# Second layernorm of a Mamba-like block: mean and variance moved from ScalarE to VectorE

## The chip, the cores and the metric

The kernel runs on one core of a Trainium2 chip. The metric is the device time of one execution in microseconds (us); less is better.

## What is computed

The input is x of 4 batches by 1024 tokens by 256 features. Three terms are added:

```
xn  = layernorm(x)                                   # first layernorm, no gain
out = x + ssm_block(xn) + ffn(xn)

ssm_block(xn):                                       # 512 inner channels, 16 states
    x_inner, z = split(xn @ W_in.T)                  # 2 x 512 channels
    x_conv = silu(conv4(x_inner) + conv_b)           # 4 taps along the tokens
    h[t]   = 0.95 * h[t-1] + x_conv[t]               # scan along the tokens
    y      = h * (s_C @ exp(B_log).T) * silu(z)      # s_C = second half of x_conv @ W_x.T
    r      = xn + y @ W_out.T
    return layernorm(r) * ln_g + ln_b                # second layernorm, eps 1e-5

ffn(xn): block-wise fp6 rounding of xn and of the weight, then xd @ wd.T + bias
```

The change is in the second layernorm. For each token it needs minus the mean of r, called nmu2, and the variance plus eps, called ve2.

## The kernel before, in words

**Tiles.** A batch is 8 token tiles of 128 tokens. Tiles 0 to 3 are half 0, tiles 4 to 7 are half 1. r of a batch lies in `rs`, the sum of x, the ffn product and later the finished output lies in `fx` (both 128 partitions x 8 tiles x 256, fp32, in SBUF). The scalars of a token (`rsum`, `nmu2`, `ssq`, `ve2`, `rstd2`, `nmr2`) are one fp32 per partition and tile, so a half of them is a 128x4 array of neighbouring elements.

**Order of the work.** Every engine has its own list of operations, `step(s)`, written out by hand. In step s the operations for `prev` (batch s-1), `here` (batch s) and `nxt` (batch s+1) are interleaved. Steps -1, 0, 3 and 4 are written out; steps 1 and 2 are two turns of a loop. An engine runs its list strictly in order, so an operation that waits holds everything behind it on its engine. The decorator `of_half` leaves out half 1 of the last batch, which is handled in two pairs of tiles (4 and 5, 6 and 7) behind step 4.

**The second layernorm before the change**, for half g of batch b:

1. TensorE's `out_tile(b, t)` (L831 to L860) fills one of two PSUM banks. VectorE's `take` (L1057) makes r of the tile and its sum over the features (L1063, `r_done`), and then x plus the ffn product (L1066, `obank_free`). `out_tile(t+2)` waits for that bank. The first `take` of a half also waits until that half of the batch before has been stored.
2. ScalarE's `squares` (L656): four times `square` (L662), which waits for `r_done` of its own tile only, and computes the square of (sum - 256 r) with its sum over the features (L667, `sq_done`). Then `moments` (L670) makes nmu2 from the sum (L672) and ve2 from the squares (L674), each one small operation on 128x4.
3. GpSimd's `rstd_2` (L435) waits for both, raises ve2 to the power -1/2 (L439) and multiplies by nmu2 (L441, `nmr2_ready`).
4. ScalarE's `norm_2` (L690) normalises the four tiles (L693). GpSimd's `scale_g` (L452) multiplies by the gain (L460). VectorE's `finish` (L1070, L1079) adds r to `fx`, and SyncE's queue stores the half (L349).

For the pairs of the last batch the same is done by `squares_pair` (L677), `rstd_2_pair` (L443, L447 and L449), then one tile on ScalarE (`norm_2_pair`, L686) and one on VectorE (L1189), and on VectorE the gain (L1194) and the sum (L1197), in `finish_pair` (L1185).

**Other operations that the steps name.** On GpSimd: `conv_tap0` (L401, last tap of the convolution), `gate` (L409, h times silu(z)), `rstd_1` (L387 power, L392, L394, for the first layernorm), `y_low` (L418) and `dequantise` (L431). On VectorE: `conv_tap2` and `conv_tap1` (L999), `scan` (L1028), `token_stats` (L936), `aggregate` (L944), `mean_var` (L951 and L952), `block_max` (L961), `block_scale` (L969), `block_inverse` (L975), `quantise` (L982), `xn_low` (L988), `xd_low` (L994), `s_low` (L1034), `y_product` (L1041) and `y_low` (L1048). On ScalarE: `normalise` (L590), `xn_high` (L598), `silu_z` (L634), `silu_x` (L639), `s_high` (L646) and `taps` (L623, L627). The three steps that hold a `prev` and a `here` are 1, 2 and 3.

**Order around the change.** VectorE in a step: scan 1, take 3 of `prev`, scan 2, token_stats, aggregate, quantise 0, mean_var, quantise 1, s_low, take 4, scan 3, y_product 0 to 2, ..., take 7, y_product 3, xd_low 0, block_max 1, block_scale 0, xd_low 1, y_low 3, finish half 0 of `prev`, block_inverse 0, conv_tap2 0 of `nxt`, conv_tap1 0, block_scale 1, take 0 of `here`. ScalarE: silu_x 3, squares of half 0, silu_z 2, s_high, normalise 0, silu_z 3, normalise 1, norm_2 half 0, xn_high, ..., y_high 3, taps 0 of `nxt`, squares of half 1, taps 1, norm_2 half 1, silu_x 0, taps 2. GpSimd: conv_tap0 2 and 3, gate 1, rstd_1 half 0, gate 2, rstd_1 half 1, rstd_2 half 0, dequantise 0, gate 3, scale_g half 0, dequantise 1, y_low 0 to 2, rstd_2 half 1, conv_tap0 0 of `nxt`, scale_g half 1, conv_tap0 1, gate 0.

Of the kernel before, what the change touches and what calls it, by code (L numbers as in the profile page):

```python
# [44 lines left out]
LN_EPS = 1e-5  # L45
# [16 lines left out]
def build(nc, x, w_in, conv_w, conv_b, w_x, b_log, w_out, ln_g, ln_b, ffn_w, ffn_b, out):  # L62
# [13 lines left out]
    with ExitStack() as ctx:  # L76
# [6 lines left out]
        def sem(name):  # L83
            return ctx.enter_context(nc.semaphore(name))
# [287 lines left out]
        def _(pool):  # L372
# [61 lines left out]
            @of_half  # L434
            def rstd_2(b, g):  # L435
                cols = tiles(g)
                wait(pool, nmu2_ready, 2 * b + g + 1)
                wait(pool, ve2_ready, 2 * b + g + 1)
                pool.tensor_tensor(rstd2[:, cols], ve2[:, cols], minus_half[:, 0:HT], ALU.pow).then_inc(rstd2_ready, 1)  # L439
                wait(pool, rstd2_ready, 2 * b + g + 1)  # L440
                pool.tensor_tensor(nmr2[:, cols], nmu2[:, cols], rstd2[:, cols], ALU.mult).then_inc(nmr2_ready, 1)  # L441

            def rstd_2_pair(i):  # L443
                cols = PAIRS[i]
                pool.wait_ge(nmu2_ready, pair_count(i))
                pool.wait_ge(ve2_ready, pair_count(i))
                pool.tensor_tensor(rstd2[:, cols], ve2[:, cols], minus_half[:, 0:2], ALU.pow).then_inc(rstd2_ready, 1)  # L447
                pool.wait_ge(rstd2_ready, pair_count(i))
                pool.tensor_tensor(nmr2[:, cols], nmu2[:, cols], rstd2[:, cols], ALU.mult).then_inc(nmr2_ready, 1)  # L449
# [83 lines left out]
        def _(act):  # L533
# [121 lines left out]
            @of_half  # L655
            def squares(b, g):  # L656

                for t in range(g * HT, (g + 1) * HT):
                    square(b, t)
                moments(b, tiles(g))  # L660

            def square(b, t):  # L662

                wait(act, r_done, NT * b + t + 1)
                if t >= 2:
                    wait(act, sq_done, NT * b + t - 1)
                act.activation(sq_out[:, t % 2, :], rs[:, t, :], ACT.Square, bias=rsum[:, t:t + 1], scale=-float(DM),  # L667
                               accum_out=ssq[:, t:t + 1]).then_inc(sq_done, 1)

            def moments(b, cols):  # L670

                act.activation(nmu2[:, cols], rsum[:, cols], ACT.Copy, scale=-1.0 / DM).then_inc(nmu2_ready, 1)  # L672
                wait(act, sq_done, NT * b + cols.stop)
                act.activation(ve2[:, cols], ssq[:, cols], ACT.Copy, scale=1.0 / DM ** 3,  # L674
                               bias=LN_EPS).then_inc(ve2_ready, 1)

            def squares_pair(i):  # L677
                for t in range(PAIRS[i].start, PAIRS[i].stop):
                    square(LAST, t)
                moments(LAST, PAIRS[i])  # L680

            def norm_2_pair(i):

                t = PAIRS[i].start
                act.wait_ge(nmr2_ready, pair_count(i))
                act.activation(rs[:, t, :], rs[:, t, :], ACT.Identity, bias=nmr2[:, t:t + 1],  # L686
                               scale=rstd2[:, t:t + 1]).then_inc(pair_norm_act, 1)

# [231 lines left out]
        def _(dve):  # L920
# [136 lines left out]
            def take(b, t):  # L1057
                if t % HT == 0:
# [65 lines left out]
            def step(s):  # L1124
# [58 lines left out]
            every_step(dve, step)  # L1183

            def finish_pair(i):  # L1185
                cols = PAIRS[i]
                t = cols.stop - 1
                dve.wait_ge(nmr2_ready, pair_count(i))
                dve.tensor_scalar(rs[:, t, :], rs[:, t, :], rstd2[:, t:t + 1], nmr2[:, t:t + 1],  # L1189
                                  ALU.mult, ALU.add).then_inc(pair_norm_dve, 1)  # L1190

                dve.wait_ge(pair_norm_dve, i + 1)
                dve.wait_ge(pair_norm_act, i + 1)
                dve.tensor_tensor(rs[:, cols, :], rs[:, cols, :],  # L1194
                                  g_row[:, :].unsqueeze(1).broadcast_to([P, 2, DM]), ALU.mult).then_inc(pair_scaled, 1)
                dve.wait_ge(pair_scaled, i + 1)
                dve.tensor_tensor(fx[:, cols, :], fx[:, cols, :], rs[:, cols, :], ALU.add).then_inc(pair_done, 1)  # L1197

            take(LAST, PAIRS[1].start)
            take(LAST, PAIRS[1].start + 1)  # L1200
            finish_pair(0)
            finish_half(LAST, 0)
            finish_pair(1)


# [29 lines left out]
```

## Time and profile before

| what | value |
|---|---|
| median of 3 runs | 267.0 us (266.34 to 268.03) |
| the profiled execution, its own time | 267.0 us |
| its span, first to last instruction | 265.1 us |
| mean granted TensorE clock | 0.950 of full speed |
| one turn of the loop (from the scan of chunk 2 in step 1 to that in step 2) | 58.06 us (93.49 to 151.55) |

The span is what the views of the trace show; 1.9 us of the execution's own time lie around it. A timeline row says when an instruction started, how long it took, its engine and line, and in square brackets how long its engine sat idle before it and who released it. A duration contains any time in which the instruction had been started but could not get at its operands.

### The profile page before, as it was taken

How to read it: one execution, taken by the hardware profiler on the slowest of the kernel's cores; microseconds unless marked ns; L12 is line 12 of the kernel's file. 1: busy time of each engine (PE TensorE's matmuls, PEld its weight loads, DVE VectorE, ACT ScalarE, POOL GpSimd, SP SyncE). 2: the span in 40 equal slices, each digit the busy share in tenths (PEclk: the TensorE clock that was granted, in tenths of full speed). 3: DMA queues.
4: the chain of work that ended last, by engine and by line, in shares of the span. 5: the costliest groups of instructions: out<-in, count | busy, mean ns of one | idle time of the engine just before them, and what ended most of it. 6: DMA issues, size and time to landing. Idle time of an engine off the chain costs nothing.

```text
span 265.1 us, 3798 instructions
## 1 busy us (share of the span) xinstructions
PE 216.9 (82%) x1252; PEld 181.2 (68%) x1252; DVE 226.8 (86%) x335; ACT 159.8 (60%) x258; POOL 202.3 (76%) x127
## 2 busy tenths in 40 slices
PE   0369957788999999869999878799999998576970
PEld 0348735357898957768988746688988587476960
DVE  4899999998999799588899999589999999784355
ACT  2798573468843656728976174838957443763450
POOL 1427999999738699979496899968597989983152
PEclk9999997979999999979999999979999999959995
DMA  7955000000000000005202000000202000002204
GB/s 237 280 187 157 1 2 0 0 1 0 0 2 1 2 0 1 2 0 159 79 2 79 0 0 0 0 0 0 79 0 79 0 2 0 0 0 83 79 0 158
DMA packets 10773, 11.12 MB, mean 42 GB/s; under 512 B 648, under 2 KB 10120, under 8 KB 10760
## 3 DMA queue, kind: packets, MB, share of 16 engines
q1 hardware_dynamic: 9488, 9.96, 11.5%
q10 hardware_dynamic: 1272, 0.99, 1.4%
q8 instruction: 7, 0.11, 0.2%
q14 instruction: 6, 0.05, 0.1%
HBM read 6.76 MB, written 4.19 MB: 41 GB/s over the span
## 4 chain that ended last, share of the span: by engine, by line
POOL 31%; DVE 19%; PE 18%; issue 16%; ACT 10%; DMA 4%; POOLq 1%; DVEq 0%; ACTq 0%; SPq 0%
POOL hy L409 10%; POOL xc L401 7%; POOL rstd_now L387 4%; DVE hy L1028 4%; DVE xc L999 4%; PE slot L756 3%; DMA y<-fx 3%; PE obank L852 2%; PE obank L859 2%; PE obank L851 2%; PE slot L760 2%; PE slot L762 2%; PE slot L761 2%; ACT xn L590 2%; DVE fx L1079 2%
## 5 line engine op out<-in xcount | busy, mean ns | idle before, releaser
L760 PE MATMUL slot<-xn_hi,w_in_lo 128*128 128x512 f32 x128 | 53.1, 415 | 6.6 <-ACT sz L634 3.7
L401 POOL TENSOR_TENSOR xc<-xc,tap 128x1021 f32<-128x1021 f32 x16 | 46.1, 2883 | 14.8 <-DVE xc L999 14.8
L761 PE MATMUL slot<-xn_lo,w_in_hi 128*128 128x512 f32 x128 | 51.9, 406 | 0.0
L762 PE MATMUL slot<-xn_hi,w_in_hi 128*128 128x512 f32 x128 | 51.8, 405 | 0.0
L409 POOL TENSOR_TENSOR hy<-hy,sz 128x1024 f32<-128x1024 f32 x16 | 48.9, 3058 | 1.3 <-ACT sz L634 1.3
L1028 DVE TENSOR_TENSOR_SCAN hy<-decay,xc 128x1024 f32<-128x1024 f32 x16 | 45.4, 2840 | 0.6 <-ACT xc L639 0.6
L999 DVE SCALAR_TENSOR_TENSOR xc<-slot,cw,xc 128x1023 f32<-128x1023 f32 (+1 forms) x32 | 40.2, 1264 | 1.8 <-ACT tap L627 1.3
L760 PEld LDWEIGHTS slot<-xn_hi,w_in_lo 128*128 128x128 f32 x128 | 24.9, 195 | 17.3 <-ACT sz L634 4.6
L852 PE MATMUL obank<-w_out_hi,y_hi 128*128 128x256 f32 x128 | 34.1, 296 | 0.0
L851 PE MATMUL obank<-w_out_lo,y_hi 128*128 128x256 f32 x128 | 34.0, 293 | 0.0
L639 ACT ACTIVATE xc<-xc 128x1024 f32<-128x1024 f32 x16 | 17.0, 1061 | 24.6 <-POOL xc L401 24.6
L418 POOL TENSOR_TENSOR y_lo<-hy,y_hi 128x1024 fp32r<-128x1024 f32 x11 | 27.1, 2493 | 4.5 <-ACT y_hi L653 4.5
L1063 DVE SCALAR_TENSOR_TENSOR rs<-x_in,rstd,obank 128x256 f32<-128x256 f32 x32 | 15.0, 469 | 17.7 <-PE obank L859 12.4
L762 PEld LDWEIGHTS slot<-xn_hi,w_in_hi 128*128 128x128 f32 x128 | 24.8, 194 | 6.0
L761 PEld LDWEIGHTS slot<-xn_lo,w_in_hi 128*128 128x128 f32 x128 | 24.8, 194 | 5.0
L623 ACT ACTIVATE xc<-slot,cb,cw 128x1024 f32<-128x1024 f32 x16 | 19.2, 1202 | 12.3 <-PE slot L762 12.3
L590 ACT ACTIVATE xn<-x_in,nmr,rstd 128x256 f32<-128x256 f32 (+1 forms) x32 | 16.6, 590 | 16.3 <-POOL rstd L394 16.3
L851 PEld LDWEIGHTS obank<-w_out_lo,y_hi 128*128 128x128 f32 x128 | 25.8, 202 | 0.0
L852 PEld LDWEIGHTS obank<-w_out_hi,y_hi 128*128 128x128 f32 x128 | 25.7, 201 | 0.0
L653 ACT ACTIVATE y_hi<-hy 128x1024 fp32r<-128x1024 f32 x16 | 16.4, 1051 | 13.5 <-PE obank L859 13.5
L634 ACT ACTIVATE sz<-slot 128x1024 f32<-128x1024 f32 x16 | 16.4, 1025 | 11.4 <-POOL hy L409 11.1
L859 PE MATMUL obank<-w_out_hi,y_lo 128*128 128x256 f32 x128 | 21.8, 295 | 0.0
(105 smaller groups left out, 529.1 us busy)
## 6 DMA issues: line engine op xcount, KB each, us to landing
y<-fx SPq DMA_DIRECT2D x7, 512.0 KB, 2.9
x_in<-L_attn_x SPq DMA_DIRECT2D x3, 1024.0 KB, 5.6
x_in<-L_attn_x SPq DMA_DIRECT2D x2, 512.0 KB, 4.0
rs<-L_attn_W_in SPq DMA_DIRECT2D x2, 512.0 KB, 9.0
fx<-L_attn_W_out SPq DMA_DIRECT2D x1, 512.0 KB, 12.4
y<-fx SPq DMA_DIRECT2D x2, 256.0 KB, 2.1
fx<-L_ffn_weight ACTq DMA_DIRECT2D x1, 256.0 KB, 6.7
xc<-L_attn_B_log ACTq DMA_DIRECT2D x1, 256.0 KB
```

The lines of the kernel that those rows point to most:

```text
L401: pool.tensor_tensor(xc[:, c, TAPS - 1:], xc[:, c, TAPS - 1:], tap0[:, c % 2, 0:n], ALU.add).then_inc(conv_ready, 1)
L409: pool.tensor_tensor(hy[:, c, :], hy[:, c, :], sz[:, :], ALU.mult).then_inc(hsz_ready, 1)
L418: pool.tensor_tensor(y_lo[:, c, :], hy[:, c, :], y_hi[:, c, :].bitcast(F32), ALU.subtract).then_inc(ylo_pool, 1)
L590: act.activation(xn[:, t, :], x_in[:, b % XS, t, :], ACT.Identity, bias=nmr1[:, t:t + 1], scale=rstd1[:, b % XS, t:t + 1]).then_inc(xn_rea ...
L760: pe.matmul(dst, w_lo, m_hi, start=first, stop=False)
L761: pe.matmul(dst, w_hi, m_lo, start=False, stop=False)
L762: return pe.matmul(dst, w_hi, m_hi, start=False, stop=last)
L851: pe.matmul(bank[:, 0:DM], y_hi[:, c, tok], w_out_lo[:, c, :], start=c == 0, stop=False)
L852: pe.matmul(bank[:, 0:DM], y_hi[:, c, tok], w_out_hi[:, c, :], start=False, stop=False)
L859: mm = pe.matmul(bank[:, 0:DM], y_lo[:, c, tok], w_out_hi[:, c, :], start=False, stop=c == NCH - 1)
L999: dve.scalar_tensor_tensor(xc[:, c, back:], slot[SLOT_X[c]][:, 0:SEQ - back], cw[:, c, k:k + 1], xc[:, c, back:], ALU.mult, ALU.add).then_ ...
L1028: dve.tensor_tensor_scan(hy[:, c, :], decay[:, 0:1].broadcast_to([P, SEQ]), xc[:, c, :], 0.0, ALU.mult, ALU.add).then_inc(scan_done, 1)
```

## The change

`moments` goes from ScalarE. Its two operations are made by VectorE, as `mean_2` and `var_2` (`mean_2_pair` and `var_2_pair` for the pairs), at places written into VectorE's list. The squares are now of (r + nmu2), so that each square needs nmu2 of its whole half, where it needed only its own tile's sum. GpSimd's `rstd_2` waits for ve2 alone. The two semaphores of the pairs' normalisation are replaced by `norm_ready`.

```diff
 # GpSimd: rstd_2 and rstd_2_pair
-                wait(pool, nmu2_ready, 2 * b + g + 1)
                 wait(pool, ve2_ready, 2 * b + g + 1)
...
-                pool.wait_ge(nmu2_ready, pair_count(i))
                 pool.wait_ge(ve2_ready, pair_count(i))
 # ScalarE
             def squares(b, g):
+                wait(act, nmu2_ready, 2 * b + g + 1)
                 for t in range(g * HT, (g + 1) * HT):
-                    square(b, t)
-                moments(b, tiles(g))
-
-            def square(b, t):
-                wait(act, r_done, NT * b + t + 1)
-                if t >= 2:
-                    wait(act, sq_done, NT * b + t - 1)
-                act.activation(sq_out[:, t % 2, :], rs[:, t, :], ACT.Square, bias=rsum[:, t:t + 1], scale=-float(DM),
-                               accum_out=ssq[:, t:t + 1]).then_inc(sq_done, 1)
-
-            def moments(b, cols):
-                act.activation(nmu2[:, cols], rsum[:, cols], ACT.Copy, scale=-1.0 / DM).then_inc(nmu2_ready, 1)
-                wait(act, sq_done, NT * b + cols.stop)
-                act.activation(ve2[:, cols], ssq[:, cols], ACT.Copy, scale=1.0 / DM ** 3,
-                               bias=LN_EPS).then_inc(ve2_ready, 1)
+                    if t >= 2:
+                        wait(act, sq_done, NT * b + t - 1)
+                    act.activation(sq_out[:, t % 2, :], rs[:, t, :], ACT.Square, bias=nmu2[:, t:t + 1],
+                                   accum_out=ssq[:, t:t + 1]).then_inc(sq_done, 1)
 
             def squares_pair(i):
+                act.wait_ge(nmu2_ready, pair_count(i))
                 for t in range(PAIRS[i].start, PAIRS[i].stop):
-                    square(LAST, t)
-                moments(LAST, PAIRS[i])
+                    act.wait_ge(sq_done, NT * LAST + t - 1)
+                    act.activation(sq_out[:, t % 2, :], rs[:, t, :], ACT.Square, bias=nmu2[:, t:t + 1],
+                                   accum_out=ssq[:, t:t + 1]).then_inc(sq_done, 1)
 # VectorE
+            @of_half
+            def mean_2(b, g):
+                cols = tiles(g)
+                wait(dve, r_done, NT * b + HT * (g + 1))
+                dve.tensor_scalar(nmu2[:, cols], rsum[:, cols], -1.0 / DM, None, ALU.mult).then_inc(nmu2_ready, 1)
+
+            @of_half
+            def var_2(b, g):
+                cols = tiles(g)
+                wait(dve, sq_done, NT * b + HT * (g + 1))
+                dve.tensor_scalar(ve2[:, cols], ssq[:, cols], 1.0 / DM, LN_EPS, ALU.mult, ALU.add).then_inc(ve2_ready, 1)
 # VectorE: step
                 scan(here, 2)
+                mean_2(prev, 0)
                 token_stats(nxt, 1)
...
                 s_low(here)
+                var_2(prev, 0)
                 take_tile(prev, 4)
...
                 xd_low(here, 0)
+                mean_2(prev, 1)
                 block_max(nxt, 1)
...
                 conv_tap2(nxt, 0)
+                var_2(prev, 1)
                 conv_tap1(nxt, 0)
 # VectorE: behind the last step (mean_2_pair and var_2_pair are the same operations on 128x2)
+            mean_2_pair(0)
             take(LAST, PAIRS[1].start)
+            var_2_pair(0)
             take(LAST, PAIRS[1].start + 1)
+            mean_2_pair(1)
             finish_pair(0)
+            var_2_pair(1)
             finish_half(LAST, 0)
             finish_pair(1)
 # norm_2_pair (ScalarE) and finish_pair (VectorE): both now count into norm_ready, and the gain waits for
+                dve.wait_ge(norm_ready, NT * LAST + cols.stop)
```

## Rows read from the trace of the kernel before

**Rows 1.** The page: busy time of each engine, share of the span, instructions.
```profile
PE 216.9 (82%) x1252; PEld 181.2 (68%) x1252; DVE 226.8 (86%) x335; ACT 159.8 (60%) x258; POOL 202.3 (76%) x127
```

**Rows 2.** The page: chain that ended last, share of the span by engine.
```profile
POOL 31%; DVE 19%; PE 18%; issue 16%; ACT 10%; DMA 4%; POOLq 1%; DVEq 0%; ACTq 0%; SPq 0%
```

**Rows 3.** Groups by line: shapes, count, busy us, mean ns, idle before.
```profile
L667 ACT ACTIVATE sq_out<-rs,rsum 128x256 bf16<-128x256 f32 x32 | 15.9, 499 | 7.5 <-DVE rs L1063 7.4
...
L674 ACT ACTIVATE ve<-ssq 128x4 f32<-128x4 f32 (+1 forms) x9 | 1.8, 205 | 0.0
L672 ACT ACTIVATE nmu<-rsum 128x4 f32<-128x4 f32 (+1 forms) x9 | 1.7, 191 | 0.0
...
L951 DVE TENSOR_SCALAR nm<-mv 128x4 f32<-128x4 f32 x8 | 1.3, 160 | 0.1
```

**Rows 4.** Timeline, VectorE, second half of step 2: start, us, instruction.
```profile
181.78 0.72 DVE L969 TENSOR_SCALAR s<-amax 128x32 f32<-128x32 f32 x1
182.53 1.22 DVE L994 TENSOR_TENSOR xd_lo<-slot,xd_hi 128x1024 fp32r<-128x1024 f32 x1
183.67 2.23 DVE L1048 TENSOR_TENSOR y_lo<-hy,y_hi 128x1024 fp32r<-128x1024 f32 x1
185.83 1.21 DVE L1079 TENSOR_TENSOR fx<-fx,rs 128x1024 f32<-128x1024 f32 x1
...
189.64 0.17 DVE L969 TENSOR_SCALAR s<-amax 128x32 f32<-128x32 f32 x1
190.42 0.48 DVE L1063 SCALAR_TENSOR_TENSOR rs<-x_in,rstd,obank 128x256 f32<-128x256 f32 x1 [0.61 <-DMA y<-fx]
```

**Rows 5.** Timeline, GpSimd, the same stretch.
```profile
177.70 7.13 POOL L418 TENSOR_TENSOR y_lo<-hy,y_hi 128x1024 fp32r<-128x1024 f32 x3 [2.27 <-ACT y_hi L653]
187.88 1.01 POOL L439 TENSOR_TENSOR rstd<-ve,minus_half 128x4 f32<-128x4 f32 x1 [3.06 <-ACT ve L674]
...
189.80 2.00 POOL L401 TENSOR_TENSOR xc<-xc,tap 128x1021 f32<-128x1021 f32 x1 [0.64 <-DVE xc L999]
```

**Rows 6.** Timeline, VectorE, first half of step 2.
```profile
151.55 3.30 DVE L1028 TENSOR_TENSOR_SCAN hy<-decay,xc 128x1024 f32<-128x1024 f32 x1
...
161.18 2.90 DVE L1028 TENSOR_TENSOR_SCAN hy<-decay,xc 128x1024 f32<-128x1024 f32 x1
...
170.77 1.22 DVE L988 TENSOR_TENSOR xn_lo<-slot,xn_hi 128x1024 fp32r<-128x1024 f32 x1 [3.31 <-ACT xn_hi L598]
```

**Rows 7.** Timeline, GpSimd, first half of step 2.
```profile
152.66 4.38 POOL L409 TENSOR_TENSOR hy<-hy,sz 128x1024 f32<-128x1024 f32 x1
...
159.54 2.40 POOL L409 TENSOR_TENSOR hy<-hy,sz 128x1024 f32<-128x1024 f32 x1
161.88 3.00 POOL L387 TENSOR_TENSOR rstd_now<-ve,minus_half 128x4 f32<-128x4 f32 x1
```

**Rows 8.** Timeline, ScalarE, first half of step 2.
```profile
157.13 1.03 ACT L634 ACTIVATE sz<-slot 128x1024 f32<-128x1024 f32 x1 [1.13 <-POOL hy L409]
...
165.78 2.08 ACT L590 ACTIVATE xn<-x_in,nmr,rstd 128x256 f32 x4 [2.71 <-POOL rstd L394]
```

**Rows 9.** Timeline, VectorE, the end of the kernel.
```profile
249.82 0.48 DVE L1063 SCALAR_TENSOR_TENSOR rs<-x_in,rstd,obank 128x256 f32<-128x256 f32 x1 [1.52 <-PE obank L859]
...
256.57 0.48 DVE L1063 SCALAR_TENSOR_TENSOR rs<-x_in,rstd,obank 128x256 f32<-128x256 f32 x1 [1.45 <-PE obank L859]
...
259.08 1.22 DVE L1079 TENSOR_TENSOR fx<-fx,rs 128x1024 f32<-128x1024 f32 x1
...
261.81 0.69 DVE L1197 TENSOR_TENSOR fx<-fx,rs 128x512 f32<-128x512 f32 x1
```

**Rows 10.** Timeline, GpSimd, the end of the kernel.
```profile
254.66 2.39 POOL L460 TENSOR_TENSOR rs<-rs,g_row 128x1024 f32<-128x1024 f32 x1
258.07 0.92 POOL L447 TENSOR_TENSOR rstd<-ve,minus_half 128x2 f32<-128x2 f32 x1 [1.01 <-ACT ve L674]
259.07 1.28 POOL L449 TENSOR_TENSOR nmr<-nmu,rstd 128x2 f32<-128x2 f32 x1
```

More of the change, by code:

```diff
@@ L253, in build @@
         pair_done = sem("pair_done")
-        pair_norm_act = sem("pair_norm_act")
-        pair_norm_dve = sem("pair_norm_dve")
         NPOOL = len(YLO_POOL)
@@ L686, in norm_2_pair @@
                 act.activation(rs[:, t, :], rs[:, t, :], ACT.Identity, bias=nmr2[:, t:t + 1],
-                               scale=rstd2[:, t:t + 1]).then_inc(pair_norm_act, 1)
+                               scale=rstd2[:, t:t + 1]).then_inc(norm_ready, 1)
             @of_half
@@ L1183, in _, with mean_2_pair, var_2_pair @@
             every_step(dve, step)
+            def mean_2_pair(i):
+                cols = PAIRS[i]
+                dve.wait_ge(r_done, NT * LAST + cols.stop)
+                dve.tensor_scalar(nmu2[:, cols], rsum[:, cols], -1.0 / DM, None, ALU.mult).then_inc(nmu2_ready, 1)
+            def var_2_pair(i):
+                cols = PAIRS[i]
+                dve.wait_ge(sq_done, NT * LAST + cols.stop)
+                dve.tensor_scalar(ve2[:, cols], ssq[:, cols], 1.0 / DM, LN_EPS, ALU.mult, ALU.add).then_inc(ve2_ready, 1)
             def finish_pair(i):
@@ L1189, in finish_pair @@
                 dve.tensor_scalar(rs[:, t, :], rs[:, t, :], rstd2[:, t:t + 1], nmr2[:, t:t + 1],
-                                  ALU.mult, ALU.add).then_inc(pair_norm_dve, 1)
-                dve.wait_ge(pair_norm_dve, i + 1)
-                dve.wait_ge(pair_norm_act, i + 1)
+                                  ALU.mult, ALU.add).then_inc(norm_ready, 1)
+                dve.wait_ge(norm_ready, NT * LAST + cols.stop)
                 dve.tensor_tensor(rs[:, cols, :], rs[:, cols, :],
```

## The prediction

> **What bounds the kernel now.** I read the page first. No engine is full: VectorE is busy for 86% of the span, TensorE 82%, GpSimd 76%, ScalarE 60% [rows 1]. The chain that ended last is spread too: GpSimd 31%, VectorE 19%, TensorE 18%, ScalarE 10% [rows 2]. So an operation on ScalarE is worth little, and one on VectorE is worth what it delays. The groups by line then give the prices of what moves [rows 3], and the timelines of the three engines, laid beside each other, show where each moved operation would stand [rows 4 to 10].
>
> Those timelines show something that decides this case: **VectorE and GpSimd hold each other up**. A block_scale (L969, a tensor_scalar on 128x32 neighbouring fp32 elements) takes 0.17 us at 189.64, when GpSimd is idle, but 0.72 us at 181.78 [rows 4]. GpSimd was then in the middle of three subtractions of 7.13/3 = 2.38 us from 177.70; the second ended at 177.70 + 4.76 = 182.46, and L969 ended at 182.50 [rows 5]. It waited for the end of one GpSimd instruction. Scans do the same: the scan of chunk 2 takes 3.30 us from 151.55 and ends at 154.85; the gate that GpSimd had started at 152.66 takes 4.38 us and ends at 157.04, 2.2 after the scan [rows 6, 7]. The two take turns, and who waits goes next. What reads PSUM doesn't wait: L994 keeps 1.22 us beside L418 [rows 4, 5].
>
> **The change, part by part.** The sum is made against the profiled execution: span 265.1, own time 267.0, the median of the runs shown.
>
> *ScalarE loses* nine pairs of small operations, 191 and 205 ns [rows 3], started some 0.13 apart: 0.3 us per half. ScalarE mostly waits for others, so I count 0. The squares cost the same with nmu2 as bias (499 ns, four in 2.0 us).
>
> *GpSimd's dropped wait* costs and gives nothing: nmu2 is there before ve2 in both kernels. The same goes for the pairs' merged semaphores: the count in norm_ready is reached by the same last instruction.
>
> *VectorE gains* nine pairs of tensor_scalars on 128x4 or 128x2. Nothing of this size on neighbouring elements stands in the trace. From below: L951, 128x4 with every second element read, mean 160 ns [rows 3], and the next instruction starts 0.07 after it. From above: L969, which waits for the GpSimd instruction in progress, up to 4.4 us of it if that is itself being held [rows 4, 7]. I take L969's behaviour, since the new operations read and write neighbouring fp32 in SBUF as it does, and none of the eight L951 shows a wait that it had to make: they fall where GpSimd is idle, at the end of an instruction or in a power operation. The Trainium skill has a rule that speaks for this ("SBUF — State Buffer", Who interferes with whom): a tensor_scalar in a two-port mode and a GpSimd instruction exclude each other for a whole instruction, and "VectorE: DVE Perf Modes" (Mode 2×_2P) asks for an even outermost count, which 4 and 2 are. By that rule the time is the forecast; with the price of L951 it is the first rival.
>
> Now each place, for step 2; step 1 has the same pattern.
>
> 1. *mean_2, half 0* stands behind the scan that ends at 154.85. The gate is waiting there and goes first, to 157.04; mean_2 is done at 157.2. ScalarE's squares of half 0, which in this kernel are over before 157.13, run from 157.2 to 159.2, and silu_z 2 behind them starts 2.1 late (157.13 [rows 8]), so gate 2 could start at 160.3, not at 159.54. VectorE meanwhile does token_stats (1.4), aggregate and quantise 0 late; quantise 1 then has the port to 161.2, and gate 2 runs from there, 161.2 to 163.5, against an end of 161.94 [rows 7]: 1.5 late.
> 2. *var_2, half 0*, behind s_low, meets gate 2 and waits to 163.5. So scan 3 goes from about 164.4 to 166.6 instead of 161.18 to 164.08 [rows 6]. But this gives something back: rstd_1 of half 1 took 3.00 us at 161.88 because scan 3 held it; free it takes 1.01, as L439 does [rows 5, 7]. It ends at 164.5 instead of 164.88, and normalise 1 (165.78 [rows 8]) isn't late. The delayed rstd_2 makes norm_2 and xn_high 0.2 to 0.4 late. Net 0.2 us per step; bounds -2.0 (the whole power time comes back and VectorE's idle time behind y_product 2 covers the rest) and +1.5 (nothing comes back).
> 3. *mean_2, half 1*, behind xd_low 0, is issued at 180.7 and waits for the second subtraction to 182.5. GpSimd starts the third, to 184.9. block_max runs 182.5 to 183.7; block_scale, which waited 0.55 before, now waits for the third, to 185.0. xd_low 1 starts at 185.0 instead of 182.53 [rows 4], and TensorE's x_half 2 waits for it. y_low 3 finds GpSimd idle (1.2 instead of 2.23) and ends at 187.4 instead of 185.90; finish and the store are 1.4 late, and take 0 of the next half, which waits for the store (0.61 of idle [rows 4]), as well.
> 4. *var_2, half 1*, behind conv_tap2: its squares are done, no wait. But ve2, ready at 187.8 for the power at 187.88, now comes at 190.0, because VectorE reaches it so late: rstd_2 190.2, conv_tap0 about 191.4 instead of 189.80 [rows 5], norm_2 and scale_g 1.9 late. Scan 0 then waits for scale_g, and finish 1 for conv_tap0: 2.1 late on VectorE, which works without a break from there into the next half.
>
> So half 1 costs 2.1 us in steps 1 and 2. In step 3 there is no nxt: no block_scale to be caught twice and no scan 0. mean_2 there waits for y_low on GpSimd, and the delay of take 5 by var_2 half 0 comes on top; I get 1.4 us from the same working (bounds 0 and 2.8, one GpSimd instruction and one small one).
>
> 5. *The tail.* In step 4 mean_2 and var_2 of half 0 stand ahead of take 4. All four squares now come after take 3: ve2 is 1.7 us late, and take 4 starts at 250.6 instead of 249.82 [rows 9]. Tiles come every (256.57 - 249.82)/3 = 2.25 us, so the bank is back at 251.5, while TensorE ends tile 5 some 0.3 ahead of its take at 252.07: hidden by 0.2. But scale_g moves from 254.66 to about 256.3 and ends at 258.7 [rows 10]. mean_2_pair(1), issued behind take 7 at 257.3, waits for it to 258.8. Only then can either square of the last pair start (done 259.8), where one was done and the other ran at 257.1. On VectorE finish_pair(0) (0.4 + 0.7 + 0.7) comes before var_2_pair(1), which is so done at 260.7. Right behind is finish_half, 1.22 us with two SBUF inputs; it gets the port before the power, as it did before the product, whose 1.28 at 259.07 ends with it [rows 9, 10]. Power and product (0.7 + 0.2) end at 262.75 against 260.35: 2.4 us. Bounds 1.0 (finish_half doesn't win the port, 1.2 off) and 3.2 (take 4's cover fails and TensorE ends 0.8 later).
>
> **Sum.** 2 x 0.2 + 2 x 2.1 + 1.4 + 2.4 = 8.4 us, so 267.0 + 8.4 = 275.4 us.
>
> **Rivals.**
>
> *A. The small operations don't wait* for GpSimd. For it: L951 and its price; eight L951 at 160 ns on average [rows 3]. Against: L969 whenever GpSimd was busy. Then half 0 costs 0 (mean_2 at 154.9, squares 155.0 to 157.0, just before silu_z 2), half 1 some 0.2 (small operations, var_2 0.85 after the old ve2 and hidden behind taps and the store's wait), and the tail 1.9: L1194 must still wait for scale_g to 258.7, and var_2_pair(1) still stands behind it and before finish_half. 267.0 + 3 x 0.2 + 1.9 = 269.5 us.
>
> *B. Nothing comes back in half 0.* Gate 2's 1.5 us stay, since VectorE's y_products are 2.6 late and TensorE's transposes and out_tile 6 with them. For it: VectorE leads that chain. Against: it idles 3.31 us behind them [rows 6]. 275.4 + 3 x 1.3 = 279.3 us.
>
> *C. Faster.* The power of rstd_1 runs free of scan 3. If VectorE's 3.31 us of idle time ahead of xn_low [rows 6] takes the rest, xn_high comes up to 2.0 us earlier in steps 1 and 2, and as much again in step 3, where rstd_2 is the one freed: -6.0. It wins only if half 1's second wait doesn't occur (block_scale slips in before the third subtraction), leaving 0.2 per step, so 267.0 - 6.0 + 0.6 + 2.4 = 264.0 us. It decides from the point where what comes back in half 0 exceeds what half 1 and the tail cost. Against: norm_2 of half 0 stands before xn_high on ScalarE and waits for a power that is later than now.
>
> **Chances.** Forecast 0.60, A 0.24, B 0.11, C 0.05. The forecast's own bounds: half 0 and the tail by -1.4 to +0.8, step 3 by 1.4 either way, half 1 by 0.6 a turn. The range runs from 269.0, which takes in A, to 279.0, just short of B. A measurement of this kernel tells about 1% (2.7 us) from no change. C is faster; A lies at the bound, and I count most of it as same; with the rest slower: 0.04, 0.22, 0.74.
>
> **What would show it.** In the changed kernel's timeline of VectorE, mean_2 of half 0 should end with gate 1 on GpSimd, about 2.2 us after its scan, and mean_2 of half 1 with one of the three y_low; squares of half 0 should start 3.5 us after silu_x 3; rstd_1 of half 1 should take 1 us, not 3; the turn of the loop should be about 2.3 us longer than 58.06. At the end, mean_2_pair(1) should end with scale_g and the last power with finish_half. If all small operations take 0.16 us, it is A. If the mean_2 of half 1 waits but take 0 isn't late, the store was not what set it. The prediction is wrong if the turn is within 1 us of 58.06.

## The result

The changed kernel takes 273.53 us (median of 4 runs, 272.72 to 274.57) against 266.67 us (median of 4, 265.73 to 268.03). The ratio is 1.0268, with a 95% interval from 1.0221 to 1.0315: slower, 6.9 us where 8.4 were forecast.

The page of the changed kernel, first the busy time and then the chain by engine. In the changed kernel's file mean_2 is L1060 and var_2 L1066 (L1191 and L1196 for the pairs), the squares are L659 and L666, and the other lines have moved by at most thirteen: scan L1015, quantise L969, block_scale L956, xd_low L981, y_low L1035, finish L1078, take L1050, gate L407, rstd_1 L385, rstd_2 L436.

```profile
span 272.2 us, 3762 instructions
...
PE 217.7 (80%) x1252; PEld 180.9 (66%) x1252; DVE 236.1 (87%) x353; ACT 157.8 (58%) x240; POOL 198.4 (73%) x127
...
DVE 32%; PE 31%; issue 16%; ACT 11%; POOL 5%; DMA 2%; DVEq 1%; ACTq 0%; POOLq 0%; SPq 0%
```

Beside [rows 1] ScalarE is busy 2.0 us less and VectorE 9.3 us more, for eighteen operations that should take 0.16 us each, 2.9 us. The rest is waiting inside instructions. Beside [rows 2] VectorE's share of the chain has gone from 19% to 32%.

The timeline of VectorE in the changed kernel, first half of step 2, which answers to [rows 6]:

```profile
154.26 3.31 DVE L1015 TENSOR_TENSOR_SCAN hy<-decay,xc 128x1024 f32<-128x1024 f32 x1
...
157.49 2.28 DVE L1060 TENSOR_SCALAR nmu<-rsum 128x4 f32<-128x4 f32 x1
...
164.93 1.21 DVE L1066 TENSOR_SCALAR ve<-ssq 128x4 f32<-128x4 f32 x1
...
166.79 2.27 DVE L1015 TENSOR_TENSOR_SCAN hy<-decay,xc 128x1024 f32<-128x1024 f32 x1
...
174.51 1.23 DVE L975 TENSOR_TENSOR xn_lo<-slot,xn_hi 128x1024 fp32r<-128x1024 f32 x1 [2.07 <-ACT xn_hi L594]
```

GpSimd in the same stretch, which answers to [rows 7]:

```profile
155.38 4.36 POOL L407 TENSOR_TENSOR hy<-hy,sz 128x1024 f32<-128x1024 f32 x1
...
162.94 3.18 POOL L407 TENSOR_TENSOR hy<-hy,sz 128x1024 f32<-128x1024 f32 x1 [1.64 <-ACT sz L630]
166.07 1.01 POOL L385 TENSOR_TENSOR rstd_now<-ve,minus_half 128x4 f32<-128x4 f32 x1
167.30 1.76 POOL L390 TENSOR_TENSOR nmr<-nm,rstd_now 128x4 f32<-128x4 f32 x1 [0.22 <-POOL rstd_now L385]
```

ScalarE, which answers to [rows 8]:

```profile
159.81 0.51 ACT L659 ACTIVATE sq_out<-rs,nmu 128x256 bf16<-128x256 f32 x1 [3.30 <-DVE nmu L1060]
...
161.79 1.00 ACT L630 ACTIVATE sz<-slot 128x1024 f32<-128x1024 f32 x1
...
169.53 2.08 ACT L586 ACTIVATE xn<-x_in,nmr,rstd 128x256 f32 x4 [2.29 <-POOL rstd L392]
```

mean_2, four elements per partition, takes 2.28 us and ends at 159.77 with the gate (155.38 + 4.36 = 159.74). The squares start at 159.81, after 3.30 us in which ScalarE waits. var_2 takes 1.21 us, to the end of the next gate. The power of rstd_1 takes 1.01 us in place of 3.00, but the product behind it takes 1.76 in place of 0.20: it is now the one that the scan holds up. Everything here is 2.71 us (154.26 - 151.55) later by the clock of the trace; with that taken off, normalise 1 starts at 166.82 and not at 165.78 [rows 8], and xn_low at 171.80, not at 170.77 [rows 6].

Second half of step 2 on VectorE, answering to [rows 4], then GpSimd, answering to [rows 5]:

```profile
183.20 1.82 DVE L1060 TENSOR_SCALAR nmu<-rsum 128x4 f32<-128x4 f32 x1
...
186.07 1.31 DVE L956 TENSOR_SCALAR s<-amax 128x32 f32<-128x32 f32 x1
187.29 1.21 DVE L981 TENSOR_TENSOR xd_lo<-slot,xd_hi 128x1024 fp32r<-128x1024 f32 x1
...
192.06 0.15 DVE L1066 TENSOR_SCALAR ve<-ssq 128x4 f32<-128x4 f32 x1
...
194.16 0.48 DVE L1050 SCALAR_TENSOR_TENSOR rs<-x_in,rstd,obank 128x256 f32<-128x256 f32 x1 [0.62 <-PE obank L846]
```

```profile
180.24 7.10 POOL L416 TENSOR_TENSOR y_lo<-hy,y_hi 128x1024 fp32r<-128x1024 f32 x3 [1.05 <-ACT y_hi L649]
192.29 1.01 POOL L436 TENSOR_TENSOR rstd<-ve,minus_half 128x4 f32<-128x4 f32 x1 [4.95 <-DVE ve L1066]
```

mean_2 waits for the second subtraction (180.24 + 2 x 2.37 = 184.98), and block_scale now for the third (187.34). xd_low 1 starts at 187.29, 184.58 without the 2.71, against 182.53. TensorE shows what that does; its first matmul of x_half 2:

```profile
188.56 0.50 PE L747 MATMUL slot<-xn_hi,w_in_lo 128*128 128x512 f32 x1 [2.07 <-DVE xd_lo L981]
```

The end of the kernel on VectorE, answering to [rows 9], and on GpSimd, answering to [rows 10]:

```profile
261.50 0.48 DVE L1050 SCALAR_TENSOR_TENSOR rs<-x_in,rstd,obank 128x256 f32<-128x256 f32 x1 [1.20 <-PE obank L846]
...
262.25 1.42 DVE L1191 TENSOR_SCALAR nmu<-rsum 128x2 f32<-128x2 f32 x1
263.58 0.40 DVE L1202 TENSOR_SCALAR rs<-rs,rstd,nmr 128x256 f32<-128x256 f32 x1
...
265.35 0.16 DVE L1196 TENSOR_SCALAR ve<-ssq 128x2 f32<-128x2 f32 x1
265.42 1.22 DVE L1078 TENSOR_TENSOR fx<-fx,rs 128x1024 f32<-128x1024 f32 x1
...
268.85 0.69 DVE L1209 TENSOR_TENSOR fx<-fx,rs 128x512 f32<-128x512 f32 x1
```

```profile
261.30 2.34 POOL L456 TENSOR_TENSOR rs<-rs,g_row 128x1024 f32<-128x1024 f32 x1
265.59 1.60 POOL L443 TENSOR_TENSOR rstd<-ve,minus_half 128x2 f32<-128x2 f32 x1 [1.95 <-DVE ve L1196]
```

From take 7 to the end of the last sum it was 262.50 - 256.57 = 5.93 us; it is 269.54 - 261.50 = 8.04.

The starts of VectorE's instructions cut each run into stretches. This table is worked out from the timelines of all the kernels below, one execution of each; "to take 0" runs from the scan of chunk 2 to take 0, in steps 1 and 2, "step 3" from that scan in step 3 to take 7 of the last batch, "tail" from there to the end of the last sum.

| kernel | ratio (95% interval) | to take 0, steps 1, 2 | step 3 | tail |
|---|---|---|---|---|
| before | 1 | 38.94, 38.87 | 48.59 | 5.93 |
| changed | 1.0268 (1.0221 to 1.0315) | 41.37, 39.90 | 49.68 | 8.04 |
| e1 single elements | 1.0003 (0.9953 to 1.0053) | 37.73, 39.19 | 47.82 | 8.19 |
| e2 free squares | 1.0244 (1.0183 to 1.0304) | 39.96, 39.64 | 49.28 | 7.88 |
| e3 half 0 back | 1.0169 (1.0081 to 1.0257) | 41.85, 41.56 | 48.10 | 8.20 |
| e4 half 1 back | 1.0097 (1.0063 to 1.0131) | 38.79, 38.72 | 48.96 | 8.19 |
| e5 tail back | 1.0180 (1.0095 to 1.0264) | 40.16, 41.39 | 50.03 | 5.94 |
| e6 mean_2 moved | 1.0093 (1.0061 to 1.0125) | 38.87, 38.80 | 48.67 | 8.05 |
| e7 spaced sums | 1.0245 (1.0181 to 1.0309) | 39.95, 40.02 | 49.69 | 8.05 |
| e9 e1 and tail back | 0.9936 (0.9897 to 0.9975) | 39.23, 37.68 | 47.75 | 5.94 |
| e11 var_2 first | 1.0041 (0.9996 to 1.0086) | 39.01, 37.66 | 47.80 | 7.01 |

The stretch ahead of the table, in which none of these kernels differs, ends between 92.95 and 95.88 us, and from take 0 to the next scan the changed kernel takes 18.78 and 17.66 us against 19.12 and 17.56. The changed kernel's 7.1 us of longer span are 0.62 in that run-up, 2.43 + 1.03 to take 0, -0.24 from take 0 to the scan, 1.09 in step 3, 2.11 in the tail and 0.06 behind it.

The turn of the loop, by which the prediction wanted to be judged, is 41.37 + 18.78 = 60.15 us against 58.06: 2.09 us longer, where 2.3 were forecast. The next turn is 39.90 + 17.66 = 57.56 us against 38.87 + 17.56 = 56.43, only 1.13 longer. The experiments show what makes the two differ.

### The profile page after: what moved, and what is told of

The parts are those of the page before. It is cut to its first block, busy times and chain, and to the rows that moved or that the text cites. A ratio compares the mean times of both kernels' runs of the same rounds, so it can differ in the third digit from the quotient of the medians.

```text
span 272.2 us, 3762 instructions
## 1 busy us (share of the span) xinstructions
PE 217.7 (80%) x1252; PEld 180.9 (66%) x1252; DVE 236.1 (87%) x353; ACT 157.8 (58%) x240; POOL 198.4 (73%) x127
## 4 chain that ended last, share of the span: by engine, by line
DVE 32%; PE 31%; issue 16%; ACT 11%; POOL 5%; DMA 2%; DVEq 1%; ACTq 0%; POOLq 0%; SPq 0%
DVE hy L1015 6%; DVE xc L986 4%; DVE nmu L1060 4%; PE slot L747 4%; PE slot L749 4%; PE slot L748 4%; PE obank L839 3%; PE obank L838 3%; PE obank L846 3%; DVE hy L1028 3%; POOL hy L407 2%; ACT xn L586 2%; PE obank L749 2%; PE obank L747 2%; PE obank L748 2%
## 5 line engine op out<-in xcount | busy, mean ns | idle before, releaser
L747 PE MATMUL slot<-xn_hi,w_in_lo 128*128 128x512 f32 x128 | 54.9, 429 | 10.2 <-DVE xd_lo L981 4.1
L407 POOL TENSOR_TENSOR hy<-hy,sz 128x1024 f32<-128x1024 f32 x16 | 49.6, 3099 | 6.5 <-ACT sz L630 6.5
L749 PE MATMUL slot<-xn_hi,w_in_hi 128*128 128x512 f32 x128 | 53.2, 416 | 0.0
L748 PE MATMUL slot<-xn_lo,w_in_hi 128*128 128x512 f32 x128 | 53.2, 416 | 0.0
L1015 DVE TENSOR_TENSOR_SCAN hy<-decay,xc 128x1024 f32<-128x1024 f32 x16 | 44.0, 2756 | 0.0
L839 PE MATMUL obank<-w_out_hi,y_hi 128*128 128x256 f32 x128 | 32.8, 287 | 0.0
L838 PE MATMUL obank<-w_out_lo,y_hi 128*128 128x256 f32 x128 | 32.6, 285 | 0.0
L748 PEld LDWEIGHTS slot<-xn_lo,w_in_hi 128*128 128x128 f32 x128 | 25.8, 202 | 5.3
L1050 DVE SCALAR_TENSOR_TENSOR rs<-x_in,rstd,obank 128x256 f32<-128x256 f32 x32 | 15.1, 470 | 12.5 <-PE obank L846 9.5
L839 PEld LDWEIGHTS obank<-w_out_hi,y_hi 128*128 128x128 f32 x128 | 24.6, 192 | 0.0
L659 ACT ACTIVATE sq_out<-rs,nmu 128x256 bf16<-128x256 f32 x28 | 13.9, 500 | 17.9 <-DVE nmu L1060 17.9
L743 PE MATMUL slot<-ident,xn 128*128 128x128 f32 x64 | 10.3, 313 | 15.6 <-ACT xn L586 10.7
```

Of the source, the lines that this page charges most:

```text
L407: pool.tensor_tensor(hy[:, c, :], hy[:, c, :], sz[:, :], ALU.mult).then_inc(hsz_ready, 1)
L747: pe.matmul(dst, w_lo, m_hi, start=first, stop=False)
L748: pe.matmul(dst, w_hi, m_lo, start=False, stop=False)
L749: return pe.matmul(dst, w_hi, m_hi, start=False, stop=last)
L838: pe.matmul(bank[:, 0:DM], y_hi[:, c, tok], w_out_lo[:, c, :], start=c == 0, stop=False)
L839: pe.matmul(bank[:, 0:DM], y_hi[:, c, tok], w_out_hi[:, c, :], start=False, stop=False)
```

## The experiments

**e1: does the size of the small operation matter?** The same values, one tile at a time, so that each instruction has one element per partition.

```diff
-                dve.tensor_scalar(nmu2[:, cols], rsum[:, cols], -1.0 / DM, None, ALU.mult).then_inc(nmu2_ready, 1)
+                for t in range(cols.start, cols.stop):
+                    ins = dve.tensor_scalar(nmu2[:, t:t + 1], rsum[:, t:t + 1], -1.0 / DM, None, ALU.mult)
+                ins.then_inc(nmu2_ready, 1)
```
(and var_2 and the pairs likewise)

> As the changed kernel, but each mean_2 and var_2 is made by one tensor_scalar per tile, on one element per partition (33 more instructions on VectorE in all, 0.07 us apart). Theory P (the cost is that a small tensor_scalar on several neighbouring elements waits for the GpSimd instruction in progress): one element can't be spread over two ports, so none of them waits; mean_2 of half 0 is over within 0.4 us of its scan, the squares start right behind silu_x 3, and the time is that of rival A, 267.0 + 2.5 = 269.5 us, ratio 1.005 to 1.013. Rival S (any tensor_scalar takes the port, whatever its size): the first of the four waits as mean_2 did, 2.28 us, and the time stays at a ratio of 1.025 to 1.03. Rival D (the order itself costs, squares of a half behind one common nmu2 and var_2 ahead of takes, and the port little): again 1.02 or more, though no small operation is longer than 0.2 us.

Its groups by line (busy us, mean ns, idle before):

```profile
L1069 DVE TENSOR_SCALAR ve<-ssq 128x1 f32<-128x1 f32 x28 | 2.3, 139 | 2.1 <-ACT sq_out L659 2.1
L1061 DVE TENSOR_SCALAR nmu<-rsum 128x1 f32<-128x1 f32 x28 | 2.2, 138 | 0.0
```

None of the 64 (there are 64 small operations now, in place of 18) waits, and the ratio is 1.0003 (medians 268.26 and 266.91 us, 0.5% apart). Theory P holds in its mechanism, and S and D fall; its time, 269.5 us or a ratio of 1.005 to 1.013, was too high. What goes is the loop's loss: the two stretches to take 0 are 1.2 us shorter and 0.3 longer than before the change and step 3 is 0.8 shorter, while the tail hardly moved, 8.19 us. So the tail's loss is not mean_2_pair(1)'s wait:

```profile
256.29 0.21 DVE L1196 TENSOR_SCALAR nmu<-rsum 128x1 f32<-128x1 f32 x2
256.41 1.71 DVE L1210 TENSOR_SCALAR rs<-rs,rstd,nmr 128x256 f32<-128x256 f32 x1
...
259.49 0.21 DVE L1203 TENSOR_SCALAR ve<-ssq 128x1 f32<-128x1 f32 x2
```

These are rows of VectorE's timeline in e1. The normalisation of 128x256 behind mean_2_pair(1) now does the waiting for scale_g, 1.71 us against 0.40, and var_2_pair(1) is as late as ever.

**e3, e4, e5: which part costs?** Each makes one part again on ScalarE, with the squares of (sum - 256 r) for it.

```diff
+        def on_act(b, g):
+            return (g == 0 and not is_last(b))    # e3; e4: g == 1; e5: g == 0 and is_last(b), and the pairs
...
             def squares(b, g):
+                if on_act(b, g):
+                    for t in range(g * HT, (g + 1) * HT):
+                        square(b, t)
+                    moments(b, tiles(g))
+                    return
```

> As the changed kernel, but nmu2, the squares and ve2 of half 0 of batches 0 to 2 are again made on ScalarE as before the change, which takes the 2.28 and 1.2 us waits of mean_2 and var_2 out of the first half of steps 1 to 3. By the sum of the prediction half 0 costs 0.2 us a step, since rstd_1 no longer waits for scan 3, and 0.5 to 1 in step 3: 272.0 to 273.0 us, ratio 1.020 to 1.024. Rival (the 2.28 us wait and the 3.3 us late squares are what the loop pays for, nothing comes back): 1.5 us in each of three steps goes, 269 us, ratio 1.010 or less.

> As the changed kernel, but half 1 of batches 0 to 2 is again made on ScalarE. Half 1 is what costs in the loop, by way of block_scale, xd_low 1 and the store: xd_low 1 starts 2.4 us earlier again, 1.5 us a step in steps 1 and 2 and about 1 in step 3 come back, 269.5 to 270.5 us, ratio 1.010 to 1.015. Rival (half 1's wait is covered by TensorE's work and half 0 is what costs): under 1 us in all comes back, ratio 1.023 or more.

> As the changed kernel, but half 0 of the last batch and the two pairs are again made on ScalarE, with the semaphores of before. The stretch from the start of take 7 of the last batch to the end of the last sum was 5.93 us before and is 8.04 us in the changed kernel; it goes back to 5.9 to 6.0, and 2.1 us come back: 271.4 us, ratio 1.017 to 1.021. Rival (the end only shows what the loop has lost before, for instance through the stores): under 1 us comes back, ratio 1.024 or more.

e5 gave what was expected: tail 5.94 us, 2.1 us less, ratio 1.018; of 4 runs, its interval holds the rival's 1.024 as well, and it is the stretch that decides. e4 gave more: 1.0097, and with half 1 gone the loop is free, 38.79 and 38.72 us to take 0 against 38.94 and 38.87, although its mean_2 and var_2 of half 0 wait as before. So half 0 costs nothing in steps 1 and 2 as the times stand. e3's ratio, 1.0169, has an interval (1.0081 to 1.0257) that holds its forecast and also its rival's 1.010, and decides nothing; its stretches don't fall but rise, to 41.85 and 41.56. That is half 1 alone: 2.7 to 2.9 us, where the changed kernel has 2.43 and 1.03. What varies with it is TensorE's granted clock behind the idle time that the late xd_low 1 leaves it. Windows over the end of half 1 (the shown stretch, busy us of PE, PEld, DVE, ACT and POOL with counts, granted clock, DMA), first e3, then the changed kernel:

```profile
125.00:136.08 11.08, 9.01 (x43) 7.34 (x42) 9.00 (x11) 9.23 (x18) 5.96 (x5) 0.85 0.14 50
...
185.00:196.43 11.43, 9.65 (x46) 7.90 (x45) 9.36 (x12) 9.89 (x18) 6.30 (x5) 0.85 0.13 46
```

```profile
125.00:135.48 10.48, 8.42 (x40) 6.87 (x39) 8.41 (x11) 8.69 (x17) 5.38 (x4) 0.84 0.15 51
...
185.00:194.16 9.16, 7.09 (x42) 5.93 (x41) 8.54 (x11) 7.37 (x15) 4.13 (x5) 1.00 0.16 57
```

The three stretches at 0.84 to 0.85 are those that cost 2.4 to 2.9 us, the one at 1.00 cost 1.03. In the changed kernel's first window the clock is 0.50 of full speed, its lower level of 1.2 GHz, between 129 and 132 us, behind 2.06 us in which TensorE stood idle for xd_low 1. The whole cost of half 1 is thus 1.0 us by the wait itself and up to 1.9 more where the clock falls behind it; e5 shows one of each again (40.16 and 41.39, with 1.00 and 0.84). Why the clock falls in one turn and not in the other is not shown.

The clock also explains why half 0 comes out free. Windows over the end of half 0 and over half 1, kernel before, then e4:

```profile
114.50:132.43 17.93, 17.70 (x97) 15.74 (x98) 15.43 (x20) 12.86 (x22) 11.93 (x9) 0.90 0.27 88
...
172.64:190.42 17.78, 17.64 (x97) 15.71 (x98) 15.36 (x20) 12.82 (x22) 11.73 (x9) 0.90 0.08 29
```

```profile
115.00:132.95 17.95, 16.84 (x103) 14.63 (x102) 16.51 (x24) 13.71 (x24) 13.14 (x9) 1.00 0.27 88
...
172.00:190.58 18.58, 17.47 (x110) 15.28 (x109) 17.11 (x24) 14.26 (x24) 13.80 (x10) 1.00 0.08 28
```

Before the change TensorE stands idle for 2.34 us ahead of out_tile 7 of step 2 and its clock then falls; in the changed kernel and in e4 the idle time is spread over three places and only 1.10 or 1.11 is left there. From the start of out_tile 7 to take 7 it was 176.69 - 172.78 = 3.91 us; it is 179.38 - 176.53 = 2.85 in the changed kernel. That 1.06 us pays for the 1.04 by which out_tile 7 starts late. So the late start is real, and it is offset only because the clock fell there before the change. Rows of TensorE, before, then changed:

```profile
172.78 0.38 PE L841 MATMUL obank<-bias_rows,ones_r 128*128 128x256 f32 x1 [2.34 <-DVE fx L1066]
```

```profile
176.53 0.39 PE L828 MATMUL obank<-bias_rows,ones_r 128*128 128x256 f32 x1 [1.10 <-DVE fx L1053]
```

**e6: is it block_scale's second wait?**

```diff
                 xd_low(here, 0)
-                mean_2(prev, 1)
                 block_max(nxt, 1)
                 block_scale(nxt, 0)
                 xd_low(here, 1)
+                mean_2(prev, 1)
```

> As the changed kernel, but mean_2 of half 1 stands behind xd_low 1 of VectorE's list and not behind xd_low 0. Theory H (half 1 costs because mean_2's wait pushes block_scale past the start of the third subtraction and so xd_low 1, for which TensorE's next projection stands idle 2.06 us): block_scale waits once, 0.7 us, xd_low 1 comes at its old place, TensorE's idle time ahead of x_half 2 goes, and mean_2 waits for the third subtraction, which y_low 3 behind it would have waited for as well. The loop's two stretches from scan 2 to take 0 fall from 41.37 and 39.90 us to 38.8, and the time to a ratio of 1.008 to 1.014, as with half 1 back on ScalarE (1.0097). Rival (half 1 costs by late ve2, power and normalisation, wherever mean_2 stands): 1.02 or more.

VectorE's timeline in e6:

```profile
182.06 0.72 DVE L956 TENSOR_SCALAR s<-amax 128x32 f32<-128x32 f32 x1
182.70 1.21 DVE L981 TENSOR_TENSOR xd_lo<-slot,xd_hi 128x1024 fp32r<-128x1024 f32 x1
183.84 1.32 DVE L1060 TENSOR_SCALAR nmu<-rsum 128x4 f32<-128x4 f32 x1
185.07 1.21 DVE L1035 TENSOR_TENSOR y_lo<-hy,y_hi 128x1024 fp32r<-128x1024 f32 x1
```

As expected to the tenth: block_scale waits once, mean_2 does the waiting that y_low 3 would have done, the stretches are 38.87 and 38.80, the ratio 1.0093. take 0 waits for the store again, as before the change [0.61 <-DMA]. ve2 and the power are still late, but less: the power starts at 188.93, which is 0.60 us late with the 0.45 us (152.00 - 151.55) taken off by which the whole step is later, against 1.70 in the changed kernel. So e6 alone doesn't rule out that a late power costs something; that it costs next to nothing is seen in the changed kernel, where take 0 to the next scan is -0.34 and +0.10 us. In step 3 the same move takes mean_2's wait ahead of xd_low 1 from 1.18 us to 0.15. One line, three places further down, takes the loop's whole loss away.

**e7: neighbouring elements or only their count?** The sums are kept 8 bytes apart, so mean_2 reads as L951 does.

```diff
-        rsum = sb("rsum", [P, NT])
+        rsum = sb("rsum", [P, NT, 2])
...
-                dve.tensor_scalar(nmu2[:, cols], rsum[:, cols], -1.0 / DM, None, ALU.mult).then_inc(nmu2_ready, 1)
+                dve.tensor_scalar(nmu2[:, cols], rsum[:, cols, 0], -1.0 / DM, None, ALU.mult).then_inc(nmu2_ready, 1)
```

> As the changed kernel, but the sums lie 8 bytes apart, so that mean_2 reads every second fp32 (as L951 of the kernel before did) and still writes neighbouring ones; var_2 is as it was. If L951 was never held up because of its spacing (rival N, what rival A of the prediction leaned on), mean_2 of half 0 takes 0.16 us in place of 2.28 and that of half 1 0.16 in place of 1.83, and the ratio falls to about 1.01 (the tail's 2.1 us stay). If the spacing doesn't matter and only the count does (theory P), mean_2 takes 2.28 and 1.83 us again and the ratio stays at 1.02 to 1.03.

VectorE's timeline in e7:

```profile
155.98 2.28 DVE L1060 TENSOR_SCALAR nmu<-rsum 128x4 f32<-128x4 f32 x1
```

It waits as before, and the ratio stays, 1.0245. So L951 of the kernel before was not short because of its spacing. Where it stands fits: three of the eight ran in the middle of a power operation of GpSimd and took 0.15 or 0.16 us. One of them, rows of VectorE and of GpSimd, kernel before:

```profile
158.04 0.15 DVE L951 TENSOR_SCALAR nm<-mv 128x4 f32<-128x4 f32 x1
```

```profile
156.99 2.00 POOL L387 TENSOR_TENSOR rstd_now<-ve,minus_half 128x4 f32<-128x4 f32 x1
```

The Trainium skill ("VectorE: DVE Perf Modes", Mode 2×_2P) asks for source and destination in SBUF and for an outermost count above one that is even, or odd and the same on both sides. mean_2 meets that in e7 as in the changed kernel, and the trace agrees with its 2.28 us; in e1, with one element, there is no such count, and the operation takes 0.14 us.

**e2: are the late squares what costs?** The squares are again of (sum - 256 r) and wait only for their own tile.

```diff
-                wait(act, nmu2_ready, 2 * b + g + 1)
...
+                    wait(act, r_done, NT * b + t + 1)
-                    act.activation(sq_out[:, t % 2, :], rs[:, t, :], ACT.Square, bias=nmu2[:, t:t + 1],
-                                   accum_out=ssq[:, t:t + 1]).then_inc(sq_done, 1)
+                    act.activation(sq_out[:, t % 2, :], rs[:, t, :], ACT.Square, bias=rsum[:, t:t + 1],
+                                   scale=-float(DM), accum_out=ssq[:, t:t + 1]).then_inc(sq_done, 1)
```

> As the changed kernel, but the squares are again of (sum - 256 r), each waiting for its own tile's sum only; nmu2 and ve2 are still made on VectorE at the same places. Theory P (VectorE's waits cost, not ScalarE's): the waits of 1.83 us in half 1 and the late var_2_pair(1) behind finish_pair(0) are still there; silu_z 2 is back in time, but half 0 costs nothing in the changed kernel either (as the run with half 1 back showed), so the ratio stays at 1.02 to 1.028. Rival Q (what costs is that all squares of a half wait for one nmu2): 1.005 to 1.012.

1.0244: the squares are not it. With silu_z 2 back in time, the gate starts before quantise 0, which then does the waiting that var_2 did. VectorE's timeline in e2:

```profile
159.27 3.31 DVE L969 TENSOR_TENSOR xq<-xn,sinv 128x1024 fp8e4<-128x1024 f32 x1
...
164.91 0.15 DVE L1066 TENSOR_SCALAR ve<-ssq 128x4 f32<-128x4 f32 x1
```

**e9: the parts together.** e1's single elements in the loop, and the tail as in e5.

> One element per instruction for mean_2 and var_2 in the loop (as the first experiment), and half 0 of the last batch and the pairs on ScalarE as before the change. If the two parts add up, the loop of the first experiment (two stretches of 37.73 and 39.19 us) meets the old tail (5.94 us in place of 8.19): 268.3 less 2.2 is 266.0 us, ratio 0.990 to 0.997 to the kernel before. Rival (the first experiment's loop was only lucky in its granted clock): ratio 0.998 to 1.003, no difference that can be measured.

0.9936, interval 0.9897 to 0.9975, medians 266.01 and 267.14 us: faster than the kernel before by 0.6%, at the forecast's middle. The parts add up, and the tail is 5.94 us. Its loop is better than before in step 2 (37.68) and not in step 1 (39.23). The three kernels with single elements (e1, e9 and e11) show what that hangs on. In each, TensorE is idle for 2.33 or 2.34 us ahead of out_tile 7, as before the change. Where the clock then falls, the stretch to take 0 takes 39.19, 39.23 and 39.01 us, no less than the 38.94 and 38.87 of the kernel before, whose clock falls in both turns; where it stays at 1.00, it takes 37.73, 37.68 and 37.66. So in steps 1 and 2 the gain goes with a fall of the clock that is missing; with the fall there, ScalarE's lighter list has gained nothing. Step 3 is 0.8 us shorter in all three, which this doesn't explain.

**e11: what in the tail?** e1 with var_2_pair(1) ahead of finish_pair(0); the pairs count into two semaphores of their own, as before the change.

```diff
             mean_2_pair(1)
-            finish_pair(0)
             var_2_pair(1)
+            finish_pair(0)
```

> As the first experiment (one element per instruction, no small operation waits for GpSimd), but var_2_pair(1) stands ahead of finish_pair(0), and the pairs' normalisations again count into two semaphores of their own, as before the change. In the first experiment the last squares were done at 257.43 and var_2_pair(1) began only at 259.49, and the power behind it took 1.61 us, being held by finish_half. If that place in the list is what the tail costs, var_2_pair(1) runs at 257.5, the power starts when scale_g ends, at 258.0, ahead of finish_half, and the stretch from take 7 to the end of the last sum falls from 8.19 us to 6.0 to 6.8; ratio 0.992 to 0.998. Rival (the pair's squares starting late, only after the common nmu2, are what costs): the stretch stays above 7.5 us.

VectorE's timeline in e11, then GpSimd's:

```profile
259.04 0.22 DVE L1205 TENSOR_SCALAR ve<-ssq 128x1 f32<-128x1 f32 x2 [1.16 <-ACT sq_out L668]
...
260.95 1.22 DVE L1084 TENSOR_TENSOR fx<-fx,rs 128x1024 f32<-128x1024 f32 x1
```

```profile
259.33 0.80 POOL L445 TENSOR_TENSOR rstd<-ve,minus_half 128x2 f32<-128x2 f32 x1
```

The tail is 7.01 us, between the two theories. The power is free of finish_half (0.80 in place of 1.61), and 1.18 of the 2.25 us come back. The place in the list is so shown to cost half. The other 1.07 stay. VectorE stands idle for 1.16 us until the pair's two squares, which had to wait for their common nmu2, are done, with two normalisations, two products and three sums still ahead of it, which speaks for the rival. That half is argued and not shown: no run frees the squares and moves var_2_pair(1) as well, and e2, which frees the squares alone, has a tail of 7.88 us against 8.04. The ratio, 1.0041 with 0.9996 to 1.0086, missed the forecast 0.992 to 0.998; the gain in the tail is smaller, and the profiled run spent 2.2 us more than e1 in the run-up that the kernels share (95.88 against 93.65).

## Why the prediction was right, and where it was not

*That small tensor_scalars wait for GpSimd* was the step everything hung on, and it was taken from L969 on 128x32 against L951 on 128x4. It held: 2.28, 1.21 and 1.82 us, each to the end of a GpSimd instruction, and the loop's loss is gone when they don't wait (e1). The reason given for L951, where it stands, fits e7; "neighbouring elements" was more than was needed.

*Half 1, 2.1 us in steps 1 and 2.* The mechanism, mean_2 pushing block_scale behind the third subtraction and so xd_low 1, is shown by e6. The measured 2.43 and 1.03 us to take 0 average 1.7, near the 0.2 + 1.5 of half 0 and this. But the step behind it failed: another 0.6 us between take 0 and the next scan, by a late power and scale_g, wasn't there (-0.34 and +0.10 us), although the power was 1.70 us late (192.29 - 2.71 against 187.88). And it was TensorE's idle time, not the store, that ended last: take 0 waits for TensorE's out_tile [0.62 <-PE], where it waited for the store [rows 4]. The prediction had named x_half 2 as waiting and then followed the store. It also had no term for the clock, which moves this cost between 1.0 and 2.9 us. So it was luck that the turn it named came out 2.09 us longer against 2.3: in that turn the clock fell and filled the place of what wasn't there, and in the next, where it didn't fall, the same edit costs 1.13.

*Half 0, 0.2 us.* Right in size (0 by e4), wrong in what gives it back, and so right by luck. The power of rstd_1 did run in 1.01 us, but the product behind it was held for 1.76, normalise 1 came 1.04 us late and not on time, and what made up for it was TensorE running out_tile 7 at the full clock. Against the stretches of e1, e9 and e11 at the full clock (37.7 us), e4's 38.79 and 38.72 put at 1.1 us what half 0's waits cost when nothing offsets them.

*Step 3, 1.4 us*: 1.09. Which wait this is stays open in part: e6's move takes it away (48.67), but e3, whose mean_2 of half 1 waits as long, 1.18 us, has no loss either (48.10). *The tail, 2.4 us*: 2.11, with take 4 hidden as forecast. Its chain held, mean_2_pair(1) to the end of scale_g, var_2_pair(1) at 265.35, the power held by finish_half. But mean_2_pair(1)'s wait is no part of the cause: in e1 it is gone and the tail is 8.19. Rival A had said that the order alone would cost 1.9; it cost 2.26.

*The sum, 8.4 us*, stands against 6.9 by the medians and 7.1 by the spans of the two profiled executions. Of the 1.3 us between 8.4 and 7.1, 1.4 lie between take 0 and the next scan (1.2 forecast, -0.24 measured) and 0.6 in step 3 and the tail; 0.7 go the other way, in the run-up and behind the last sum, where the edit changes nothing. *Rival A* was wrong as a description of the changed kernel and right as one of e1 but for the time: 269.5 against 268.3 us. *B* and *C* didn't occur, though the delay of half 0 that B counted on was there in part, as said above. Where e9's gain of 0.6% comes from is open in part: by its profiled execution 1.2 us are step 2, where the clock doesn't fall, and 0.8 are step 3, without a cause shown; 0.9 are lost elsewhere in the loop.

## What to carry to other kernels

When an operation is moved between engines, price it by the longest time that an instruction of its kind took in the trace while the neighbour engine was busy, not by its mean or by its size; then look two instructions further down its list for what will be pushed past the next start of the neighbour. A tiny operation that must go to VectorE beside a busy GpSimd did best here when written so that it has one element per partition, or put just ahead of an instruction that would wait there anyway (e1, e6). And in the tail look at the order first: an operation that the last power waits for stood behind three that could come later, and moving it gave back 1.18 us (e11).

## What the runs showed of the hardware

- A VectorE tensor_scalar on 4 fp32 elements per partition waited for the gate or the subtraction in progress on GpSimd, up to 2.28 us, whether it read neighbouring elements or every second one (e7). During a power operation it didn't (0.15 us at 158.04, kernel before), and on 1 element it never waited, 64 times (139 ns on average).
- The two engines took turns: the one that waited when the other ended went next. mean_2, issued as the scan ended at 157.57, waited to 159.77, through a whole gate that had been waiting for the scan since 155.38.
- GpSimd is held as well, in its smallest operations: a product on 128x4 took 1.76 us beside a scan, against 0.20 free, and a power on 128x2 took 1.60 beside a sum, against 0.69.
- The granted clock of TensorE fell behind idle times of 1.78 to 2.34 us in some steps and not in others of the same kernel (window means of 0.84 and 1.00 behind 2.06 and 2.07 us in the changed kernel, 0.50 between 129 and 132 us), and equal waits went with a cost of 2.4 or 1.0 us.
